# Gathers that skip unfilled slots, with stale adjacency bits cleared by a word per slot

## The diff under test

It does three things.

- `name(T)` makes, beside `key_at`, a word per slot place, `taken` (65535 where a key stands, 0 where none does), and adds 2N to the row number of an empty place, except in tile 0.
- The indirect DMA is given a bound of N, and numbers beyond it are left out without an error; the tile keeps what the gather of an earlier query tile put there.
- `expand` first ANDs the words of bits with `taken` into a small tile `bit`, and spreads `bit` in place of the gathered words. The counts of its semaphore go from 6 to 9 a tile.

```diff
+        beyond = s.sb("beyond", [P, 2, SL], F32)
+        empty = s.sem("empty")
@@ project, name(T)
                 dve.wait_ge(slotted, T + 1)
                 of = psI[:, T % 2, :]
-                nc.vector.tensor_scalar(key_at[:, T, :], of[:, 0:SL], float(N // 2), None, ALU.add).then_inc(named, 1)
+                nc.vector.tensor_scalar(c.taken[:, T, :], of[:, 0:SL], 0.0, 65535.0, ALU.not_equal, ALU.mult)
+                nc.vector.tensor_scalar(beyond[:, T % 2, :], of[:, 0:SL], 0.0, 0.0 if T == 0 else float(2 * N), ALU.is_equal, ALU.mult).then_inc(empty, 1)
+                dve.wait_ge(empty, T + 1)
+                nc.vector.scalar_tensor_tensor(key_at[:, T, :], of[:, 0:SL], float(N // 2), beyond[:, T % 2, :], ALU.add, ALU.add).then_inc(named, 1)
                 nc.vector.tensor_copy(own_at[:, T, :], of[:, SL:SL + len(OWN)]).then_inc(named, 1)
@@ gathered_attention
+        bit = s.sb("bit", [P, SL, BW], U16)
@@ gathered_attention, gpsimd
                     nc.gpsimd.indirect_dma_start(out=kv[:, j, :], out_offset=None, in_=rowD,
-                                                 in_offset=bass.IndirectOffsetOnAxis(ap=key_at[:, T, j:j + 1], axis=0)).then_inc(slot_in[j], 16)
+                                                 in_offset=bass.IndirectOffsetOnAxis(ap=key_at[:, T, j:j + 1], axis=0),
+                                                 bounds_check=sh.N, oob_is_err=False).then_inc(slot_in[j], 16)
@@ gathered_attention, expand(T, r)
                 to = word[:, a:b, q0:q0 + wn * 16]
-                nc.vector.tensor_tensor(to.rearrange("p j (w b) -> p j w b", b=16),
-                                        kv[:, a:b, ds(sh.KV + T * BW + w0, wn)].bitcast(U16).unsqueeze(3).broadcast_to([P, n, wn, 16]),
+                nc.vector.tensor_tensor(bit[:, a:b, 0:wn], kv[:, a:b, ds(sh.KV + T * BW + w0, wn)].bitcast(U16),
+                                        c.taken[:, ds(T, 1), a:b].rearrange("p o j -> p (o j)").unsqueeze(2).broadcast_to([P, n, wn]), ALU.bitwise_and).then_inc(expanded, 1)
+                dve.wait_ge(expanded, 9 * T + 3 * r + 1)
+                dve.sem_inc(waited, 1)
+                nc.vector.tensor_tensor(to.rearrange("p j (w b) -> p j w b", b=16), bit[:, a:b, 0:wn].unsqueeze(3).broadcast_to([P, n, wn, 16]),
                                         c.bit_of[:].unsqueeze(1).unsqueeze(1).broadcast_to([P, n, wn, 16]), ALU.bitwise_and).then_inc(expanded, 1)
...
-                dve.wait_ge(expanded, 6 * T + 2 * r + 1)
+                dve.wait_ge(expanded, 9 * T + 3 * r + 2)
...
-                dve.wait_ge(expanded, 6 * T + 2 * r + 2)
+                dve.wait_ge(expanded, 9 * T + 3 * r + 3)
@@ two_graph_layers
+        c.taken = s.sb("taken", [P, NT, sh.SL], U16)
```

## The computation

```python
_a = bernoulli(0.00195312, (4096, 4096)); _a = _a | _a.T | eye      # about 0.4% of the entries set
# layer 0: h = relu(layernorm(x)); x = x + graph attention of h (masked by adj)
h = jnp.maximum(_layernorm(x, axis=-1), 0.0)
q, k, v = (einsum('nd,hdk->hnk', h, W) for W in (Wqs, Wks, Wvs))
scores = einsum('hqk,hmk->hqm', q, k) * 64 ** (-0.5)
scores = scores + 0.01 * eye - 1e16 * (1.0 - adj)
att = softmax(scores, axis=-1)
x = x + einsum('hqm,hmk,hko->qo', att, v, Wo)
```

## Baseline

| what | value |
|---|---|
| time, median of 3 runs | 2226.91 us (2226.0 to 2227.2) |
| time of the profiled execution | 2231.01 us |
| its span | 2229.4 us |
| busy in the span: PE, DVE, ACT, POOL | 2002.1, 1324.9, 1090.3, 735.2 us |
| GpSimd's gathers (q0): packets, MB | 64912, 266.50 |

### Profiler output for the unedited kernel

The page is one execution under the profiler, slowest core; times in us unless marked ns, Lnnn a source line. Parts: engine busy times, 40 slices in busy tenths (PEclk is TensorE's granted clock), DMA queues, the critical chain, the costliest instruction groups (busy, mean ns, idle before and its releaser), DMA issues. The chain is left out here.

```text
span 2229.4 us, 83512 instructions
## 1 busy us (share of the span) xinstructions
PE 2002.1 (90%) x33551; PEld 1614.2 (72%) x33551; DVE 1324.9 (59%) x2535; ACT 1090.3 (49%) x1532; POOL 735.2 (33%) x753
## 2 busy tenths in 40 slices
PE   3897999999999598998789999999999999999688
PEld 2456888888888244454478888888888888888644
DVE  4553333333332467787567777777777777777534
ACT  2662222222221332232267777777777777777411
POOL 1000000000000009999844444444444444444100
PEclk9998999999999698999899999999999999999899
DMA  5006434434430733322498889989889998889284
GB/s 174 0 0 235 161 141 164 165 141 160 169 141 25 191 117 95 92 80 86 144 300 297 290 294 299 308 294 299 288 296 302 299 299 294 291 297 301 90 302 151
DMA packets 170311, 450.08 MB, mean 202 GB/s; under 512 B 58803, under 2 KB 62900, under 8 KB 166134
## 3 DMA queue, kind: packets, MB, share of 16 engines
q0 software_dynamic: 64912, 266.50, 36.1%
q1 hardware_dynamic: 100998, 119.64, 16.7%
q10 hardware_dynamic: 4320, 62.92, 7.4%
HBM read 396.49 MB, written 52.50 MB: 201 GB/s over the span
## 5 line engine op out<-in xcount | busy, mean ns | idle before, releaser
L1737 POOL DMA_INDIRECT gt_kv<-key_value_rows,all_key_at x448 | 462.1, 1032 | 515.6 <-PE gt_psO L1807 492.4
L602 PE MATMUL ga_psO<-l_emx,ga_colsT 128*128 128x260 f16 x4096 | 473.9, 273 | 0.0
L1835 ACT ACTIVATE gt_kT<-gt_psK 128x1024 f16<-128x1024 f16 x448 | 456.0, 1018 | 13.9 <-PE gt_psK L1773 13.8
L1842 ACT ACTIVATE gt_e<-gt_psS 128x512 f32<-128x512 f32 x544 | 325.4, 598 | 241.0 <-PE gt_psS L1793 181.9
L1805 PE MATMUL gt_psO<-gt_kv,gt_phi 128*128 128x65 f16 x3584 | 376.9, 193 | 57.6 <-DVE gt_plo L1906 57.2
L602 PEld LDWEIGHTS ga_psO<-l_emx,ga_colsT 128*128 128x128 bf16 x4096 | 386.7, 97 | 54.6
L1906 DVE TENSOR_TENSOR gt_plo<-gt_e,gt_phi 128x512 f16<-128x512 f32 x544 | 376.9, 693 | 79.9
L1805 PEld LDWEIGHTS gt_psO<-gt_kv,gt_phi 128*128 128x128 f16 x3584 | 334.4, 96 | 67.2 <-issue 65.5
L1806 PE MATMUL gt_psO<-gt_kv,gt_phi 128*128 128x64 f16 x3584 | 377.2, 195 | 2.3 <-issue 2.3
L1793 PEld LDWEIGHTS gt_psS<-gt_q,gt_kT 128*128 128x128 f16 x8704 | 328.9, 98 | 67.3 <-issue 3.2
L1807 PE MATMUL gt_psO<-gt_kv,gt_plo 128*128 128x65 f16 x3584 | 375.7, 192 | 0.4 <-issue 0.4
(11 more groups left out here) (194 smaller groups left out, 2019.4 us busy)
## 6 DMA issues: line engine op xcount, KB each, us to landing
ga_rows<-in_adj ACTq DMA_DIRECT2D x30, 2048.0 KB, 7.6
key_value_rows<-pj_row SPq DMA_DIRECT2D x32, 514.0 KB, 3.1
gt_q<-query_tiles SPq DMA_DIRECT2D x128, 128.0 KB
l0v_xm<-in_x SPq DMA_DIRECT2D x8, 1024.0 KB
ga_xt<-in_x SPq DMA_DIRECT2D x32, 256.0 KB
x<-ga_x SPq DMA_DIRECT2D x32, 256.0 KB
pj_h<-x SPq DMA_DIRECT2D x8, 1024.0 KB, 6.5
query_tiles<-pj_query SPq DMA_DIRECT2D x64, 128.0 KB, 2.5
```

Of the source, the lines that this page charges most:

```text
L602: mm = nc.tensor.matmul(psO[:, k, b, 0:sh.GC], colsT[:, k, j * P:(j + 1) * P], emx[:, j, q, b * sh.GC:(b + 1) * sh.GC], start=j == 0 and q ...
L1737: nc.gpsimd.indirect_dma_start(out=kv[:, j, :], out_offset=None, in_=rowD, in_offset=bass.IndirectOffsetOnAxis(ap=key_at[:, T, j:j + 1], a ...
L1835: nc.scalar.activation(kT[:, j % KEYS, :], psK[:, j % 2, :], ACT.Copy).then_inc(keys_ready, 1)
L1842: nc.scalar.activation(e[:, par], psS[:, par], ACT.Exp, scale=scale / W_SCALE).then_inc(exp_done, 1)
```

## A guess before measuring

It took TensorE to bound the gathered stage, waiting for VectorE's mask expansions and hardly for gathers. Sum: 2227 + 21 + 4 (AND) + 3 (naming) = 2255 us, with 2238 to 2270 us holding 8 times in 10.

## Timing with the edit

Slower: a run takes 1.5% more time than it did.

The changed kernel takes 2260.79 us (2258.1 to 2261.66, 4 runs) against 2227.05 us: ratio 1.0148, 95% interval 1.0131 to 1.0166, so 33.7 us slower. The profiled execution's span grew from 2229.4 to 2260.0 us, by 30.6 us. The two numbers differ because the profiled execution of the kernel before took 2231.01 us, 4.0 us over the median of its runs, and that of the changed kernel 2261.56 us, 0.8 us over.

What follows compares the result with a forecast made beforehand.

Steps and rivals of the forecast that it cites:

- The skipped rows are worth nothing: Gathered stage: fewer gathered bytes gain 0, since TensorE hardly waits for gathers apart from 11.5 us at the stage's start.
- The size of the skip: Gathers: some 100 of 1792 places per tile estimated empty from the reference's edge density, about 5% of the gathered bytes.
- About 0.33 us an expansion, passed in full at two of three: VectorE's mask expansions: the AND costs 0.33 us; two a tile are waited for, so 2 x 32 x 0.33 = 21 us.
- The third: The tile's third mask expansion on VectorE: it has a little slack, so 4 us were allowed for its AND.
- 21 + 4: Gathered stage: 21 us from the two expansions a tile already waited for, plus 4 us for the third.
- The naming, 3 us: Projection: two more instructions and one gap a naming, 15 us of VectorE in all, of which 3 us get through.

## Afterwards

### Why the prediction was right

The main cause of the 33.7 us is the AND at the head of each mask expansion, with the wait behind it: with it taken out, and everything else of the change left in, the kernel took 2232.56 us in place of 2260.79, 28.2 us less, and the stage from the first to the last exponential shrank from 1005.1 to 977.0 us. The rest is the longer naming in the projection: with the old naming put back the kernel took 2252.49 us, 7.4 us less than the same kernel with the new one (2259.89 us, every row fetched in both). The two prices add up to 35.6 us, 1.9 us over the whole, within the spread of one kernel's runs (2258.1 to 2261.66 us). The prediction of 2255 us was 5.8 us low: about 3 us on the AND and 4 us on the naming.

- **The skipped rows are worth nothing: right.** The prediction held that TensorE waits for VectorE's low half and not for gathers. The gathers moved 14.3 MB less, but with all rows fetched again the changed kernel took 2259.89 us. Bytes that nobody waits for gave no time back, though the DMA engines' mean busy share in the stage was 0.88 before the change.
- **The size of the skip: right.** It was estimated at about 100 empty places of 1792 a tile. The gathers' queue kept its 64912 packets, and the packets under 512 bytes rose by 3095 (58803 to 61898): 99.8 for each of the 31 tiles that skip, and 14.3 MB / 3095 is about 4620 bytes less apiece. So a skipped row still goes through the queue, as a small packet.
- **About 0.33 us an expansion, passed in full at two of three: right.** The price was taken from a short instruction with a dependent one behind it (0.38 us). A query tile has three expansions, one for each region of slots. From one expansion's start to the next, the medians before and after are 10.61 and 10.92 us behind region 1's, 7.92 and 8.27 behind region 2's, and 12.01 and 12.18 behind region 0's: +0.31, +0.35 and +0.17. The third had been allowed 4 us in all; 32 x 0.17 is 5.4 us. A query tile grew from 30.54 to 31.37 us. The prediction's 25 us for this (21 + 4) compare with 24.5 us between the two traces and 28.1 us by taking the AND out. The two differ mainly through a stop of TensorE in the last query tile: it was 2.29 us in the trace of the kernel before and 1.2 us or less in every trace of the changed kernel and its edits. Whether the change did that isn't shown; that one profiled execution took 4.0 us more than the median of its kernel's runs, so the stop may be its own. The timed runs, with 28.2 us for the AND, don't have that doubt.
- **What the 0.33 us consist of.** With the AND left in as an instruction that nobody reads the kernel took 2242.58 us. Of the AND's 28.1 us in the stage 10.5 are the instruction and 17.6 the wait: without a wait the next instruction starts 0.09 us after the AND, with it 0.34 us. The Trainium skill, VectorE: DVE Perf Modes, section "The DRAIN you can't avoid", says that the next instruction starts only when the pipeline is empty and that a semaphore costs nothing extra; by that sentence alone this kernel should have been as slow as with the wait. It was 18.2 us faster (2260.79 - 2242.58), so here the measurement decides against that sentence. The same section adds that an instruction that isn't held (not made to stand until the earlier ones are done) starts earlier, and that agrees with the 0.09 us.
- **The naming, 3 us: the term that was mis-sized.** It was priced at 15 us of VectorE, of which 3 would pass. The naming grew by 0.28 us, 9 us in all, yet first to last naming grew by 6.8 us; with the old naming put back it was 228.4 us, as before the change (228.3). The missing piece is TensorE's clock. TensorE transposes the next rows in two halves, and waits for VectorE between them, four times from 860 to 1104 us. The third of these waits, TensorE's timeline before and after:

```profile
972.72 1.25 PE L1350 MATMUL pj_psT<-all_ident,pj_h 128*128 128x128 f32 x8 [2.14 <-DVE pj_hT L1492]
```

```profile
974.34 1.97 PE L1352 MATMUL pj_psT<-all_ident,pj_h 128*128 128x128 f32 x8 [3.36 <-DVE pj_hT L1494]
```

The wait grows from 2.14 to 3.36 us: two namings directly ahead of it in VectorE's order add 0.56 us, and VectorE's work ahead of those starts 1.04 us later (968.09 to 969.13), TensorE's first half only 0.40 us (969.54 to 969.94). The transposes that follow then take 1.97 in place of 1.25 us: the granted clock is 0.50 from 974.30 to 976.30 us, the lower level of 1.2 GHz, where it was 1.00 (2.4 GHz) from 972.70 to 974.00 us before. The matmuls behind them pay most (group over 860 to 1104 us, before and after; busy us, mean ns):

```profile
L157 PE MATMUL pj_psP<-pj_hT,pj_w 128*128 128x512 f16 x240 | 57.0, 394 | 0.0
```

```profile
L157 PE MATMUL pj_psP<-pj_hT,pj_w 128*128 128x512 f16 x240 | 61.1, 415 | 0.0
```

Waits are 1.9 us of the 6.8 (17.8 to 19.7 us), transposes 0.7 us (11.4 to 12.1), these matmuls 4.1 us. By place, 3.8 us lie between the starts of the third and the fourth transposing (41.63 to 45.47 us), and 2.0 us between those of the second and the third (44.57 to 46.59). Behind the second wait the clock is at the lower level in both kernels, but after the longer wait (5.18 us against 4.71) it stays there longer: the first 24 matmuls take 7.47 in place of 5.92 us. With the old naming put back the third wait was 2.10 us, the transposes behind it took 1.25 us and the matmuls 57.4 us:

```profile
969.47 1.25 PE L1352 MATMUL pj_psT<-all_ident,pj_h 128*128 128x128 f32 x8 [2.10 <-DVE pj_hT L1494]
```

In every kernel that names in the new way the wait was 3.09 us or more and the transposes took 1.97 us. The Trainium skill, TensorE: Matmul & The Clock Gate, section "What's actually happening", says that the throttled state is the default and that activity releases it; these traces agree in that, at this wait, the clock was low after the longer one and not after the shorter. The length of a wait doesn't settle it alone: in the kernel before, an earlier wait of 2.65 us, up to 836 us, left the transposes at 1.26 us, while the stop of 2.29 us in the last query tile had a granted clock of 0.57 behind it.

### What to carry to other kernels

Ask what the bounding engine waits for before saving bytes: here 14.3 MB of gathers fewer bought nothing, and a short instruction with a wait behind it, 96 times in the order of the engine that was waited for, cost 28.1 us. When an instruction must be added to such an engine, price it start to start with its dependent successor, and look for a place where its result is not needed by the very next instruction: the unread AND cost 10.5 us in place of 28.1. No run moved an AND whose result is read. And check whether an added delay lengthens a wait of TensorE, since the clock can multiply it: 1.9 us more of waiting came with 4.8 us of slower transposes and matmuls.

### What the runs showed of the hardware

- Two short VectorE instructions without a wait overlap: an AND of 0.17 us held up the next one by 0.09 us.
- With a bound GpSimd's gather took 1170 ns in the mean in place of 1032, with no row skipped too; it stayed off the path (a query tile took 30.53 us with the bound and without the AND, 30.54 us before the change).
- A row beyond the bound leaves a packet of under 512 bytes in the queue in place of one about 4620 bytes larger: the packet count stayed at 64912.
